# Layer 2's norm and choice of experts as one stage, and ScalarE clearing layer 3's sums, in a four-layer graph kernel

## The diff under test

Three things are changed. Layer 2's norm and choice of experts become one block, `norm_and_routing`: TensorE sums the raw rows weighted with 1/std, two tiles per step, instead of the normalised rows, and one number, the sum of mean/std, is subtracted; the steps of the choice stand between the normalising of the last tiles; all eight experts' first matrices and biases are loaded at the start, and the chosen ones are picked by a register. The block's wait for stored early rows moves from the end of `relational_table` to the start of `second_sum`, on SyncE, VectorE and ScalarE. ScalarE clears the sums there, by a copy of a row of zeros. Layer 1's semaphores are given back before layer 2's feed-forward (8 declarations, two shown). Of the diff from `normalise_tile` on, the removed lines are left out; they are the old `routing` and `transposed_norm` above.

```diff
-        s_xpart = [sem(f"x_part_loaded{i}") for i in range(len(PARTS))]
-        s_const, s_ident, s_ci = sem("const_step"), sem("identity_written"), sem("iota_written")
...
+        s_xpart = [passing_sem(f"x_part_loaded{i}") for i in range(len(PARTS))]
+        s_const, s_ident, s_ci = passing_sem("const_step"), passing_sem("identity_written"), passing_sem("iota_written")
...
+        nothing, s_nothing = own("nothing", [P, ROW]), sem("sum3_zeros_written")
...
+        def early_rows_stored(eng):
+            for i, stored in enumerate(late["early_stored"]):
+                eng.wait_ge(stored, 16 * len(range(i, EARLY * NB, len(late["early_stored"]))))
+
...
             def _(sp):
+                early_rows_stored(sp)
...
+            @block.scalar
+            def _(act):
+
+                early_rows_stored(act)
+                act.wait_ge(s_nothing, 1)
+                nc.scalar.copy(acc[:, :, :], nothing[:, None, :].to_broadcast([P, NT + 1, ROW])).then_inc(s_acc, 1)
...
+
+                early_rows_stored(dve)
                 first_onehot(0)
-                nc.vector.memset(acc[:, :, :], 0.0).then_inc(s_acc, 1)
+                nc.vector.memset(nothing[:, :], 0.0).then_inc(s_nothing, 1)
                 for h in range(NBLK):
                     if h + 1 < NBLK:
...
+        s_rs, s_rm, s_sums = sem("ln2_rstd_ready"), sem("ln2_shift_step"), sem("ln2_rows_summed")
+        shift, shift_sum, shift_row = own("rt_shift", [P, NT]), own("rt_shift_sum", [P, 1]), own("rt_shift_row", [1, 1])
         row_sum = own("rt_sum", [1, D])
         col = own("rt_col", [P, KD])
-        w1_raw = shared[:, 0:2 * KD * F0].rearrange("p (e k n) -> p e k n", e=2, k=KD)
+        w1_all, b1_all = own("rt_w1", [P, NE, KD, F0]), own("rt_b1", [P, NE, K0])
...
-        s_ld, s_wT, s_b2 = sem("rt_matrices_loaded"), sem("rt_weights_on_partitions"), sem("rt_b2_done")
+        s_w1, s_b1 = sem("rt_w1_loaded"), sem("rt_b1_loaded")
+        s_wT, s_b2 = sem("rt_weights_on_partitions"), sem("rt_b2_done")
+        EACH = 2
+        SUMS_AT = -(-NT // EACH) - 1
+        COL_AT, LOGITS_AT = 14, 16
+        EXP_AT = (17, 19, 21)
+
+        def turned(w):
+            return tslot(w % U).rearrange("p (k n) -> p k n", k=KD)
...
         with nc.Block() as block:
+            @block.sync
+            def _(sp):
+                for done in passing_sems:
+                    sp.sem_clear(done)
+                for e in range(NE):
+                    sp.dma_start(w1_all[:, e, :, :], w1[e, :, :].rearrange("(k p) n -> p k n", p=P)).then_inc(s_w1, 16)
+                sp.dma_start(b1_all[:, :, :], b1.rearrange("e (k p) -> p e k", p=P), allow_slow_non_contiguous=True)\
+                    .then_inc(s_b1, 16)
+                sp.wait_ge(s_idx, 1)
+                experts = [sp.value_load(idx2[0:1, i:i + 1], min_val=0, max_val=NE - 1) for i in range(2)]
+                for i, e in enumerate(experts):
+                    sp.dma_start(w2_raw[:, i, :, :], w2[ds(e, 1), :, :].rearrange("a (k p) n -> p (a k) n", p=P))\
+                        .then_inc(s_w2_loaded, 16)
+
             @block.vector
             def _(dve):
+                row_stats(dve, "ln2")
+                dve.sem_inc(s_rs, 1)
+                nc.vector.tensor_tensor(shift[:, :], mean[:, :], rstd[:, :], ALU.mult).then_inc(s_rm, 1)
+                dve.wait_ge(s_rm, 1)
+                nc.vector.tensor_reduce(shift_sum[:, :], shift[:, :], AX.X, ALU.add).then_inc(s_rm, 1)
                 link = Chain(dve, s_step)
 
                 def row(i):
@@ -1329,29 +1305,42 @@
                 def s(i):
                     return sc[0:1, i:i + 1]
 
-                nc.vector.tensor_copy(row_sum[:, :], bank[U][0:1, 0:D]).then_inc(s_sum, 1)
-                dve.wait_ge(s_col, 1)
-                nc.vector.tensor_copy(col[:, :], bank[4][:, 0:KD]).then_inc(s_mean, 1)
-                dve.wait_ge(s_lg, 1)
-                link(nc.vector.tensor_scalar(row(0), bank[0][0:1, 0:NE], 1.0 / N, None, ALU.mult))
-                link(nc.vector.tensor_tensor(row(0), row(0), br_s[:, :], ALU.add))
-
-                def softmax(n):
+                def normalise_tile(w):
+                    if w >= U:
...
+
+                        dve.wait_ge(s_T, w - U + 1)
+                    normalise(xn[:, w % U, :], x_all, w).then_inc(s_xn, 1)
+
+                def sums():
+                    dve.wait_ge(s_sums, 1)
+                    link(nc.vector.tensor_copy(shift_row[:, :], bank[7][0:1, 0:1]))
+                    nc.vector.tensor_scalar(row_sum[:, :], bank[U][0:1, 0:D], shift_row[:, :], None, ALU.subtract)\
+                        .then_inc(s_sum, 1)
+
+                def mean_on_partitions():
+                    dve.wait_ge(s_col, 1)
+                    nc.vector.tensor_copy(col[:, :], bank[6][:, 0:KD]).then_inc(s_mean, 1)
+
+                def biased_logits():
+                    dve.wait_ge(s_lg, 1)
+                    link(nc.vector.tensor_scalar(row(0), bank[7][0:1, 0:NE], 1.0 / N, None, ALU.mult))
+                    link(nc.vector.tensor_tensor(row(0), row(0), br_s[:, :], ALU.add))
+
+                def softmax_start():
                     link(nc.vector.tensor_reduce(s(0), row(0), AX.X, ALU.max))
                     nc.vector.tensor_scalar(row(0), row(0), s(0), None, ALU.subtract).then_inc(s_exp, 1)
+
+                def softmax_end(n):
                     dve.wait_ge(s_e, n)
                     link(nc.vector.tensor_reduce(s(1), row(1), AX.X, ALU.add))
                     link(nc.vector.reciprocal(s(2), s(1)))
                     link(nc.vector.tensor_scalar(row(1), row(1), s(2), None, ALU.mult))
 
+                def scale():
+                    link(nc.vector.tensor_scalar(row(2), row(1), float(N), CAP, ALU.mult, ALU.max))
+                    link(nc.vector.reciprocal(row(2), row(2)))
+                    link(nc.vector.tensor_scalar(row(3), row(2), CAP, 1.0, ALU.mult, ALU.min))
+                    link(nc.vector.tensor_tensor(row(0), row(1), row(3), ALU.mult))
 
                 def first_greatest(value, index, hot):
                     link(nc.vector.tensor_reduce(value, row(1), AX.X, ALU.max))
@@ -1361,77 +1350,123 @@
                     link(nc.vector.tensor_scalar(hot, row(4), index, None, ALU.is_equal))
                     link(nc.vector.tensor_scalar(index, index, float(NE), None, ALU.add))
 
+                def second():
+                    link(nc.vector.scalar_tensor_tensor(out=row(1), in0=row(5), scalar=-2.0, in1=row(1),
+                                                        op0=ALU.mult, op1=ALU.add))
+                    first_greatest(s(5), s(7), row(6))
+                    nc.vector.tensor_copy(idx2[:, :], sc[0:1, 6:8]).then_inc(s_idx, 1)
+                    nc.vector.tensor_scalar(sc[0:1, 8:10], sc[0:1, 4:6], s(4), None, ALU.subtract).then_inc(s_exp, 1)
+
+                def weights():
+                    dve.wait_ge(s_e, 3)
+                    link(nc.vector.tensor_reduce(s(0), sc[0:1, 10:12], AX.X, ALU.add))
+                    link(nc.vector.reciprocal(s(1), s(0)))
+                    link(nc.vector.tensor_scalar(sc[0:1, 10:12], sc[0:1, 10:12], s(1), None, ALU.mult))
+                    link(nc.vector.tensor_scalar(row(5), row(5), s(10), None, ALU.mult))
+                    nc.vector.scalar_tensor_tensor(out=row(7), in0=row(6), scalar=s(11), in1=row(5),
+                                                   op0=ALU.mult, op1=ALU.add).then_inc(s_w, 1)
+
+                for w in range(18):
+                    normalise_tile(w)
+                sums()
+                normalise_tile(18)
+                mean_on_partitions()
+                normalise_tile(19)
+                biased_logits()
+                softmax_start()
+                normalise_tile(20)
+                softmax_end(1)
+                scale()
+                softmax_start()
+                normalise_tile(21)
+                normalise_tile(22)
+                softmax_end(2)
                 first_greatest(s(4), s(6), row(5))
+                normalise_tile(23)
+                second()
+                normalise_tile(24)
+                weights()
+                for i in range(2):
+                    e = dve.value_load(idx2[0:1, i:i + 1], min_val=0, max_val=NE - 1)
+                    dve.wait_ge(s_w1h, i + 1)
+                    nc.vector.tensor_tensor(w1_l[:, i, :, :], w1_all[:, ds(e, 1), :, :].rearrange("p a k n -> p (a k) n"),
+                                            w1_h[:, i, :, :].bitcast(F32), ALU.subtract)
                 dve.wait_ge(s_b, 1)
+                link(nc.vector.tensor_copy(w_pair[:, :], bank[6][:, 0:2]))
+                nc.vector.tensor_scalar(wd8[:, :], ones[0:NE, :], bank[7][0:NE, 0:1], None, ALU.mult).then_inc(s_wT, 1)
                 dve.wait_ge(s_b2, 1)
+                nc.vector.tensor_copy(late["b2c"][:, :], bank[U][:, 0:D])
+
+            @block.gpsimd
+            def _(pool):
+                for w in range(NT):
```

(153 more changed lines are left out.)

## The computation

```python
# layer 2: x = x + _L0_ffn_ref(_layernorm(x)[None], ...)[0]     B = 1, S = 3125, E = 8
logits = jnp.mean(x, axis=1) @ Wr + br
routing_weights = jax.nn.softmax(logits, axis=-1)
...
scale = jnp.where(expected_loads > capacity, capacity / expected_loads, 1.0)
routing_weights = jax.nn.softmax(routing_weights * scale, axis=-1)
...
top_w, top_i = jax.lax.top_k(rw_tok, K)                          # K = 2, the same two for every row
top_w = jax.nn.softmax(top_w, axis=-1)
h = jax.nn.gelu(jnp.einsum('nd,edf->enf', xf, W1) + b1[:, None, :], approximate=False)
y = jnp.einsum('enf,efd->end', h, W2) + b2[:, None, :]
out = jnp.einsum('ne,end->nd', w_dense, y).reshape(B, S, D)
out = _layer_norm(out + x, gamma, beta)

# layer 3: x = x + _L1_gnn_ref(_layernorm(x), ...)
h_all = jnp.einsum('ni,rio->nro', h, weight)                     # 20 relations
msg = h_all[edge_src, rel_type] * norm
agg = jax.ops.segment_sum(msg, edge_dst, num_segments=h.shape[0])
return jax.nn.relu(agg)
```

## The kernel as it stood

| | us |
|---|---|
| time, median of 3 runs (lowest to highest) | 1688.49 (1688.22 to 1692.79) |
| profiled execution: its own time | 1690.99 |
| profiled execution: span of the profile | 1689.3 |
| PE busy | 1391.8 (82%) |
| DVE busy | 889.9 (53%) |
| POOL busy | 762.7 (45%) |
| ACT busy | 418.9 (25%) |
| mean granted TensorE clock | 0.935 of full speed |

### Its profile

One profiled execution on the slowest core, in us unless ns is written; L12 is line 12 of the kernel. 1 busy time (PEld: TensorE's weight loads), 2 busy tenths in 40 slices (PEclk: granted clock), 3 DMA queues, 4 the chain that ended last, 5 costly groups with the idle time before them and its releaser, 6 DMA issues. The chain is left out here.

```text
span 1689.3 us, 24516 instructions
## 1 busy us (share of the span) xinstructions
PE 1391.8 (82%) x7354; PEld 1182.3 (70%) x7354; DVE 889.9 (53%) x2747; ACT 418.9 (25%) x848; POOL 762.7 (45%) x789
## 2 busy tenths in 40 slices
PE   1599989976699999999998874887876799399997
PEld 0589888871688878787777663666664688288886
DVE  6856576646678866222222214555555886433331
ACT  2133333313223233322212110000000577033231
POOL 0777777754000000037577775777774012523211
PEclk9899999997799999999999996999998899599999
DMA  6433333320790025479999994888765000201110
GB/s 189 155 102 104 102 99 102 102 74 1 302 420 5 0 75 189 172 275 358 333 364 375 354 369 162 264 264 264 241 206 170 1 17 34 95 30 48 39 29 22
DMA packets 139910, 274.79 MB, mean 163 GB/s; under 512 B 22537, under 2 KB 73525, under 8 KB 136432
## 3 DMA queue, kind: packets, MB, share of 16 engines
q0 software_dynamic: 35952, 97.97, 18.7%
q1 hardware_dynamic: 58380, 103.26, 16.6%
q10 hardware_dynamic: 45428, 71.73, 11.7%
HBM read 143.43 MB, written 129.45 MB: 162 GB/s over the span
## 5 line engine op out<-in xcount | busy, mean ns | idle before, releaser
L1689 POOL DMA_INDIRECT p_early_rows<-rel_d,srcrel_i x208 | 198.3, 953 | 377.6 <-ACTq L1770 299.3
L631 POOL DMA_INDIRECT hT<-xn_d,src_i x240 | 245.9, 1025 | 115.8 <-issue 67.6
L1208 PE MATMUL bank<-hT,sum_onehot 128*128 128x256 f32 x832 | 212.8, 413 | 76.9 <-DMA hT<-rel_d,srcrel_i 40.3
L1208 PEld LDWEIGHTS bank<-hT,sum_onehot 128*128 128x128 f32 x832 | 167.3, 207 | 122.3 <-DMA hT<-rel_d,srcrel_i 49.7
L1145 POOL DMA_INDIRECT hT<-rel_d,srcrel_i x208 | 204.3, 982 | 74.5 <-issue 58.5
L246 PE MATMUL bank<-p_w_h,xTh 128*128 128x512 f32 x500 | 204.7, 409 | 29.6 <-DVE hT L1867 16.1
L1867 DVE COPY hT<-bank 128x512 f32<-128x512 f32 x117 | 80.9, 692 | 261.7 <-DMA rel_d<-hT 163.2
L247 PE MATMUL bank<-p_w_l,xTh 128*128 128x512 f32 x500 | 199.8, 400 | 0.0
L248 PE MATMUL bank<-p_w_h,xTl 128*128 128x512 f32 x500 | 199.2, 398 | 0.0
L966 PE MATMUL bank<-sum_onehot,hT 128*128 128x128 f32 x960 | 144.2, 287 | 24.2 <-DMA hT<-xn_d,src_i 20.0
L966 PEld LDWEIGHTS bank<-sum_onehot,hT 128*128 128x128 f32 x960 | 134.7, 201 | 30.8 <-DMA hT<-xn_d,src_i 23.8
(11 more groups left out here) (418 smaller groups left out, 2578.5 us busy)
## 6 DMA issues: line engine op xcount, KB each, us to landing
rel_d<-hT ACTq DMA_DIRECT2D x240, 256.0 KB, 5.0
sorted_d<-f_zeros SPq DMA_DIRECT2D x25, 1072.0 KB, 25.8
early_d<-p_early_rows SPq DMA_DIRECT2D x52, 512.0 KB, 6.1
hT<-early_d SPq DMA_DIRECT2D x52, 512.0 KB, 4.2
wd_s<-in_L_ffn_Wd SPq DMA_DIRECT2D x8, 1024.0 KB, 7.9
w_raw<-in_L_gnn_weight ACTq DMA_DIRECT2D x16, 256.0 KB, 4.6
hT<-xn_d,src_i POOLq DMA_INDIRECT x240, 2.8
p_early_rows<-rel_d,srcrel_i POOLq DMA_INDIRECT x208, 5.1
```

The source lines that it names most:

```text
L631: nc.gpsimd.indirect_dma_start(out=ring[:, n % RING, j, :], out_offset=None, in_=xn_d, in_offset=bass.IndirectOffsetOnAxis(ap=src_i[:, j, ...
L1208: last = nc.tensor.matmul(bank[b][:, 0:D], onehot[:, slot, k, :], row, start=(k == 0), stop=(k == CLASSES - 1))
L1689: nc.gpsimd.indirect_dma_start(out=rows[:, i, n, :].bitcast(I32), out_offset=None, in_=rel_rows, in_offset=bass.IndirectOffsetOnAxis(ap=sr ...
```

## Expected

Each stage starts only when the one before has ended on every engine; GpSimd's 208 gathers bound layer 3's sum. 1688.5 - 10 (layer 3) - 6 (layer 2) = 1672.5 us, range 1667 to 1680.

## Timing with the edit

Faster: a run takes 0.91% less time than it did.

The changed kernel takes 1674.18 us (median of 4 runs, 1671.51 to 1675.49) against 1688.36 us before (median of 4 runs); the ratio is 0.9909, with a 95% interval of 0.9888 to 0.9931, so 15 us less, with 12 to 19 us as the interval. The profiled execution took 1671.51 us, its span is 1669.4 us: it is the fastest of the four, and the one shown of before was 2.6 us above its median, so the two spans differ by 19.9 us. Not all of that is the change's.

What follows compares the result with a forecast made beforehand.

Steps and rivals of the forecast that it cites:

- layer 2's joint stage: Layer 2, norm and choice of experts: nearly all of 21.0 us moves under the norm, 15 offset, so 6 us less.
- ScalarE's clearing: Layer 3's sum: with ScalarE clearing, the third gather takes its usual 1 us instead of 7.03, so 6 us less.
- the moved wait: Start of layer 3's sum: without the wait for landing, it opens about 1 us after SyncE's last store, some 4 us earlier.
- the 21 us between the norm's sum and the feed-forward: Layer 2: choice of experts, broadcasts and load of two experts' matrices, 21.0 us, nearly all to move under the norm.
- what comes back elsewhere: Layer 2: 15 us set against the 21, for slower transposes, ScalarE's stops and the remaining tail.
- the transposes: Layer 2's norm: two tiles summed per step crowd TensorE, then the copies set the pace; 3 to 4 us more.
- ScalarE's stops: Layer 2's norm: ScalarE stops for the exponentials and the heads of the weights; no size of its own given.
- The tail: Layer 2, before the feed-forward: rest of w1, broadcast and b2 keep 6 to 9 us.

## Looking back

### Why the time was forecast right and two of its three terms were not

The measured gain is 14.2 us by the medians (1688.36 to 1674.18) and 15.4 us by the ratio; 16 us were forecast, and the range of 1667 to 1680 us held the time. Three terms were forecast: 6 us for layer 2's joint stage, 6 for ScalarE's clearing and 4 for the moved wait. The second was right, the first too small, and the third is worth nothing.

**The main cause is layer 2's joint stage.** With it alone the kernel took 1678.66 us against 1689.4, ratio 0.9941, 10 us less; the stage from the first statistics to the feed-forward's first product went from 61.1 to 52.4 us there and to 51.5 us in the changed kernel. The prediction gave it 6 us. It named the right stretch, the 21 us between the norm's sum and the feed-forward, but the term for what comes back elsewhere, 15 us, was mis-sized: 21.0 - 9.6 = 11.4 us came back. The traces show where. The norm got longer, VectorE's last normalising ending 44.6 us into the stage instead of 34.6; that is 10.0 us, where the prediction had 3 to 4 us for the transposes and something unnamed for ScalarE's stops. The tail from there to the first product is 6.9 us, inside its 6 to 9. Together 16.9 us, and the 15 would nearly have held. But before, VectorE also stood idle for 5.5 us between its last tile and the first step of the choice, while the other engines finished the block. These 5.5 us lie ahead of the 21, the prediction didn't count them, and they went too: 16.9 - 5.5 = 11.4.

Three kernels with parts of the joint stage undone show what its parts are worth; each figure is the difference of two single traces, and traces of one stage differ by about 1 us:

- Loading all eight experts at the start is the largest single part. With the chosen experts loaded after the choice instead, the stage took 55.8 us, so 4.4 us more; with the choice moved behind the norm as well, the same load cost 57.7 - 53.2 = 4.5 us, and the kernel's median 5.3 us (1680.53 against 1675.22).
- Setting the steps of the choice between the last tiles, which looked like 9.8 us to hide, gives at most 2 us: with the choice after the last tile the stage took 53.2 us, against 51.5 and 52.4 in the two kernels with the whole joint stage (kernel 1675.22 us against 1688.64). The chain starts 4.2 us earlier and gets 2.2 us longer, because VectorE's steps stand among its tiles.
- The rest, 61.1 - 57.7 = 3.4 us, comes from the one block and the sums that are ready before the norm ends (the expert numbers are known 1.5 us earlier), and from not waiting for the biases before the matrices are split (1.9 us).

The load and the interleaving cost the same whether the other is there or not (4.4 and 4.5 us, 1.8 and 1.9 us), so they act apart from each other. The third part is what is left of the 9.6 us, and was not tried by itself.

**ScalarE's clearing was read rightly.** GpSimd issues the gathers that bound layer 3's sum, and one of them took 7.03 us while VectorE cleared the sums for 5.87 us. 6 us were forecast; with the clearing alone on ScalarE the kernel took 1683.77 us against 1689.4, ratio 0.9968, 5.4 us less. The gather took 0.99 us next to a clearing of 6.00 us on ScalarE, and all gathers took 260.0 us from first to last start instead of 266.3. The gather was long (7.03, 7.19, 7.30 us) in the three kernels where VectorE cleared, each time ending 0.9 us after the clearing, and took about 1 us in the other five. The Trainium skill, in "SBUF — State Buffer", section "SBUF: two separate sides", says that a DMA issued from GpSimd can't have its descriptors written while VectorE runs an operation in a mode that takes the port pair which the two engines share, and that ScalarE never waits for that pair. If the clearing is such an operation, the gather has to wait until it ends and these 6 us go, and the eight traces agree with that. That it is the port, and not something else of VectorE's clearing, no run here shows.

**The moved wait is worth nothing.** The step that failed was that without the wait the stage opens about 1 us after SyncE's last store, some 4 us earlier. With the wait moved alone the kernel took 1689.37 us against 1689.4, ratio 0.9999 (0.9988 to 1.0010). In the eight traces the first gather of the sum never starts less than 5.0 us after SyncE has issued its last store: 5.0 us in the kernel before, which has the wait, and 5.0 us in the changed kernel, which doesn't. SyncE spent its freed time at the end of the block (2.2 us for the landing and 1.8 us for the others became 4.1 us for the others). Nor does the gather ever start less than 9.80 us after GpSimd's last early gather; with the wait moved alone that was the later of the two, to the hundredth the same as in two kernels that keep the wait. The prediction counted the wait that it saw as the whole cost after the store, and left out what the end of the block costs without it. What SyncE does in those 5.0 us and GpSimd in its 9.80 us no row names; that the end of the block itself waits for transfers under way would fit, and wasn't tried.

So 6 us forecast for layer 2 and 10 for layer 3 became about 10 and 5. The sum held because the two misses, about 4 us each and of opposite sign, cancel; that is luck.

### What to carry to other kernels

Before a wait at the end of a stage is moved, look at how long each engine takes from its last work to the first of the next stage, in several traces: a wait is worth nothing where another engine is the last, or where the end of the stage takes as long without it, however clearly the timeline shows it. Data that depends on a late decision may be cheaper to load whole and early than chosen and late: here that gave 4.4 us, with eight matrices loaded instead of two, in a stretch in which the DMA engines were nearly idle (busy share 0.01 before). Small serial steps set between the tiles of a busy stage save the difference of their earlier start and their own stretching, not their length.

### What the runs showed that was not expected

- The gap on GpSimd between its last early gather and the sum's first one: 9.80 us in five of the eight kernels. In the other three, with 10.10, 10.57 and 11.48 us, the sum opened 5.0 us after SyncE's last store, whether the program waited for that store there or not. Most of such a gap is no wait that stands in the program.
- Clearing 128x6968 takes ScalarE 6.00 us by a copy of one broadcast row and VectorE 5.87 us by a memset: the same work, but beside VectorE's GpSimd stood still for 6 us.
- Layer 2's first statistics started between 371.84 and 375.24 us in the five kernels that share all code ahead of them, and between 373.94 and 375.90 us in the three others, so a difference of 3 or 4 us between two single profiles says nothing until the stage that it lies in is named.
